# GNN edge attention on one core: the loop's stores of sums and scores issued by ScalarE instead of SyncE

## What was changed

ScalarE issues both stores. That of the sums of group c-9 stands at the end of turn c, behind the second copy into `e_agg` and ahead of the copy into `e_qkt`; that of the scores copied in the turn before stands between the second copy into `e_agg` and the write of `e_zr`. ScalarE makes one turn more, and waits at the end for all stores. SyncE's loop is now the loads alone. The waits on the rings' stores are as before.

```diff
--- before.py
+++ after.py
@@ -39,7 +39,6 @@
 NW = 3 * HC + F + 2 * HC
 UNROLL = 12
 PEEL = 24
-STORE_LAG = 12
 
 
 def edge_attention(nc, a, out):
@@ -976,21 +975,7 @@
                         sp.wait_ge(s_qx, n - QR + 1)
                     for j in range(TILES):
                         sp.dma_start(qw[:, k, j, :], t["q_rank"][bass.ds(first[j], P), :]).then_inc(s_q[k], 16)
-                x = c - STORE_LAG
-                if is_group(x, loop):
-                    n, k = UNROLL * i + x, x % AG
-                    sp.wait_ge(s_ags, 2 * n + 2)
-                    sp.dma_start(t["sums_d"][bass.ds(GE * n, GE), :].rearrange("(r j) c -> r (j c)", j=TILES),
-                                 agg[:, k, :, :].rearrange("p j c -> p (j c)")).then_inc(s_sst[k], 16)
-                if is_batch_end(x, loop):
-                    b, kb, ng = batch(x, i), (x // BATCH) % 2, groups_in(x, loop)
-                    sp.wait_ge(s_qktc, b + 1)
-                    sp.dma_start(t["qk_d"][:, bass.ds(BE * b, GE * ng)].rearrange("h (t e) -> t h e", e=P), qkt[0:H * TILES * ng, kb, :]).then_inc(s_qst[kb], 16)
-            every(sp, body, GROUPS + STORE_LAG)
-            for k in range(AG):
-                sp.wait_ge(s_sst[k], 16 * len(range(k, GROUPS, AG)))
-            for k in range(2):
-                sp.wait_ge(s_qst[k], 16 * len(range(k, BATCHES, 2)))
+            every(sp, body, GROUPS + 1)
 
         @block.tensor
         def _(pe):
@@ -1150,6 +1135,11 @@
                         act.wait_ge(s_zw, n)
                     nc.scalar.activation(zln[:], zs[:, x % 2, :, 0:2 * H], ACT.Ln, bias=t["eps_c"][:, 0:1], scale=1.0 / D).then_inc(s_zl, 1)
                 copy_sums(c - 9, i, loop, 1)
+                x = c - 10
+                if is_batch_end(x, loop):
+                    b, kb, ng = batch(x, i), (x // BATCH) % 2, groups_in(x, loop)
+                    act.wait_ge(s_qktc, b + 1)
+                    act.dma_start(t["qk_d"][:, bass.ds(BE * b, GE * ng)].rearrange("h (t e) -> t h e", e=P), qkt[0:H * TILES * ng, kb, :]).then_inc(s_qst[kb], 16)
                 x = c - 7
                 if is_group(x, loop):
                     n = UNROLL * i + x
@@ -1160,13 +1150,22 @@
                     nc.scalar.activation(zr[:, x % 2, :, :], zln[:, :, 0:2 * H:2], ACT.Exp, scale=-0.5).then_inc(s_zr, 1)
                     nc.scalar.activation(zw[:, x % 2, :, :, 0], zln[:, :, 1:2 * H:2], ACT.Exp, scale=-0.5).then_inc(s_zw, 1)
                 x = c - 9
+                if is_group(x, loop):
+                    n, k = UNROLL * i + x, x % AG
+                    act.wait_ge(s_ags, 2 * n + 2)
+                    act.dma_start(t["sums_d"][bass.ds(GE * n, GE), :].rearrange("(r j) c -> r (j c)", j=TILES),
+                                  agg[:, k, :, :].rearrange("p j c -> p (j c)")).then_inc(s_sst[k], 16)
                 if is_batch_end(x, loop):
                     b, kb, ng = batch(x, i), (x // BATCH) % 2, groups_in(x, loop)
                     act.wait_ge(s_qkt, b + 1)
                     if loop or x // BATCH >= 2:
                         act.wait_ge(s_qst[kb], 16 * (2 * i + (x // BATCH) // 2))
                     nc.scalar.activation(qkt[0:H * TILES * ng, kb, :], misc[0:H * TILES * ng, 0:P], ACT.Copy).then_inc(s_qktc, 1)
-            every(act, body, GROUPS + 9)
+            every(act, body, GROUPS + 10)
+            for k in range(AG):
+                act.wait_ge(s_sst[k], 16 * len(range(k, GROUPS, AG)))
+            for k in range(2):
+                act.wait_ge(s_qst[k], 16 * len(range(k, BATCHES, 2)))
 
         @block.gpsimd
         def _(pool):
```

## The program it belongs to

```python
q, k, v = (layer_norm(einsum('nf,hfd->hnd', x_node, W), g, b) for W, g, b in ...)
ke, ve  = (layer_norm(einsum('ef,hfd->hed', x_edge, W), g, b) for W, g, b in ...)
rel_k = layer_norm(concatenate([ke, k[:, src]], -1) @ relk_W + relk_b, relk_g, relk_beta)
qk = sum(q[:, dst] * rel_k, -1) / 4.0
m = segment_max(qk.T, dst); se = segment_sum(exp(qk.T - m[dst]), dst); lse = log(se) + m
rel_v = layer_norm(concatenate([ve, v[:, src]], -1) @ relv_W + relv_b, relv_g, relv_beta)
logw = qk - lse.T[:, dst]
agg = segment_sum(transpose(logw[..., None] * rel_v, (1, 0, 2)), dst)
z = layer_norm(relu(agg @ z_W + z_b), z_g, z_beta)
return layernorm(x + z.reshape(N, -1))
```

## Baseline

| | us |
|---|---|
| median of 3 runs | 3510.17 (3508.84 to 3512.82) |
| profiled execution, its own time | 3508.91 |
| its span in the trace | 3507.2 |
| VectorE busy (DVE) | 3161.7 (90%) |
| TensorE matmuls busy (PE) | 2854.2 (81%) |
| GpSimd busy (POOL) | 2584.2 (74%) |
| ScalarE busy (ACT) | 2315.6 (66%) |
| edge loop | from about 450 to 3060 |

### One profiled run, no edit

How to read it: one execution, slowest core, us unless ns; L and a number is a source line. 1 busy time by engine, 2 the same in 40 slices (tenths; PEclk the granted TensorE clock), 3 DMA queues, 4 the chain that set the end, 5 groups by cost and what they waited for, 6 DMA issues and landing times. The chain is left out here.

```text
span 3507.2 us, 75782 instructions
## 1 busy us (share of the span) xinstructions
PE 2854.2 (81%) x18540; PEld 2480.9 (71%) x18540; DVE 3161.7 (90%) x4303; ACT 2315.6 (66%) x5262; POOL 2584.2 (74%) x1988
## 2 busy tenths in 40 slices
PE   1344799999999999999999999999999999710443
PEld 1222688888888888888888888888888888610322
DVE  5545699999999999999999999999999999879666
ACT  0024588788788878878887887888888788602322
POOL 1527788888888888888888888888888888426376
PEclk6578899999999999999999999999999999955555
DMA  7143688888888888888888888888888888541322
GB/s 80 36 57 110 180 251 249 250 247 250 247 247 249 249 250 248 247 250 245 250 248 249 249 249 249 245 250 249 249 250 247 250 246 249 186 122 20 101 82 74
DMA packets 693669, 723.63 MB, mean 206 GB/s; under 512 B 126678, under 2 KB 587787, under 8 KB 693225
## 3 DMA queue, kind: packets, MB, share of 16 engines
q1 hardware_dynamic: 598630, 505.57, 46.6%
q0 software_dynamic: 84896, 211.67, 23.0%
q10 hardware_dynamic: 10084, 5.73, 1.2%
HBM read 483.77 MB, written 238.10 MB: 206 GB/s over the span
## 5 line engine op out<-in xcount | busy, mean ns | idle before, releaser
L1192 POOL DMA_INDIRECT e_rows<-node_table,e_gcol x1564 | 2180.3, 1394 | 481.8 <-issue 478.8
L1015 PE MATMUL banks<-w_edge,e_eat 128*128 128x240 f32 x6256 | 1398.9, 367 | 2.6 <-DVE e_p L1260 2.6
L1015 PEld LDWEIGHTS banks<-w_edge,e_eat 128*128 128x128 f32 x6256 | 1180.6, 190 | 113.3 <-DVE e_p L1260 11.7
L1008 PE MATMUL banks<-e_h,e_oh 128*128 128x256 f32 x3128 | 826.5, 387 | 8.1 <-ACT e_agg L1093 4.2
L1243 DVE TENSOR_REDUCE e_zs<-e_z 128x96 f32<-128x1440 f32 x391 | 646.3, 1653 | 0.3
L1008 PEld LDWEIGHTS banks<-e_h,e_oh 128*128 128x128 f32 x3128 | 533.9, 191 | 52.1 <-DVE e_h L1268 5.1
L1093 ACT ACTIVATE e_agg<-banks 128x512 f32<-128x512 f32 x782 | 465.0, 595 | 104.4 <-PE banks L1008 104.4
L1278 DVE TENSOR_REDUCE e_yvar<-e_ysq 128x64 f32<-128x960 f32 x391 | 448.4, 1147 | 39.6 <-ACT e_ysq L1123 39.6
L1260 DVE TENSOR_TENSOR e_p<-banks,e_yr 128x960 f32<-128x960 f32 x391 | 449.1, 1149 | 5.0 <-PE banks L1015 5.0
L1268 DVE TENSOR_TENSOR e_h<-e_p,e_zw 128x960 f32<-128x960 f32 x391 | 449.5, 1150 | 0.1
L1208 DVE TENSOR_TENSOR e_p<-e_p,e_rows 128x960 f32<-128x960 f32 x391 | 449.5, 1150 | 0.0
(11 more groups left out here) (332 smaller groups left out, 2737.1 us busy)
## 6 DMA issues: line engine op xcount, KB each, us to landing
tile_sums<-e_agg SPq DMA_DIRECT2D x391, 512.0 KB
e_q<-q_by_rank SPq DMA_DIRECT2D x1564, 96.0 KB
e_ea<-in_edge_attr SPq DMA_DIRECT2D x390, 256.0 KB
e_rows<-node_table,e_gcol POOLq DMA_INDIRECT x1564
edge_qk<-e_qkt SPq DMA_DIRECT2D x130, 48.0 KB
edge_lse<-m_lse SPq DMA_DIRECT2D x24, 256.0 KB
node_table<-n_tb SPq DMA_DIRECT2D x24, 240.0 KB
m_x<-edge_qk SPq DMA_DIRECT2D x3, 1792.0 KB, 21.0
```

What stands on the lines that cost most here:

```text
L1008: last = nc.tensor.matmul(agg_ps[:, (j % 2) * AW:(j % 2 + 1) * AW], oh[:, x % OR, j, :], hh[:, x % HR, j, :, :, :].rearrange("p h s d -> p ...
L1015: last = nc.tensor.matmul(out_ps[:, j // 2, (j % 2) * 2 * HC:(j % 2 + 1) * 2 * HC], eat[:, x % 4, j * P:(j + 1) * P], t["w_edge"][:, at:at ...
L1192: g.indirect_dma_start(out=rows[:, k, j, :], out_offset=None, in_=table, in_offset=bass.IndirectOffsetOnAxis(ap=gcol[:, kb, at:at + 1].bit ...
```

## Expected

The prediction took VectorE to set the loop's pace. The loop gives 0 and the drain adds 1 us: 3510.2 + 1 = 3511 us, range 3505 to 3530.

## Timing with the edit

Slower: a run takes 2.7% more time than it did.

The changed kernel takes 3606.45 us (median of 8 runs, 3601.09 to 3614.33) against 3510.95 us for the kernel before (3508.84 to 3514.83): ratio 1.0274, 95% interval 1.0262 to 1.0285. It is slower by 96 us. The forecast was 3511 us. The traces put the loss into the hardware loop: from the end of its first turn to the end of its last, 29 turns of 12 groups, ScalarE takes 2470.5 us against 2372.0 before, 98.5 us of the 101 by which the two profiled executions differ (3609.67 and 3508.91 us).

What follows compares the result with a forecast made beforehand.

Steps and rivals of the forecast that it cites:

- account of the stores: ScalarE's loop: issuing stores takes 1.97 us in three groups, against some 4 us in which it is idle there.
- VectorE sets the pace of the loop: Loop, 1500 to 2000 us: VectorE busy for all 500.00 us, ScalarE 400.90, TensorE 489.71; the change takes no work from VectorE.
- the first falls into a wait for TensorE: Sums store, 0.35 us, lands where ScalarE waits anyway: 0.72 us before copying e_oht, 0.82 us before e_qkt.
- 1.37 us of slack: Time from the end of ScalarE's e_zr write to VectorE's read, against 0.92 us for the scores store ahead of it.
- so the loop gives 0: Loop: ScalarE reaches the next e_oht some 0.6 us late, its next idle times take that back; change in time 0.
- The strongest way to slower: Loop: e_qkt copy 0.3 us later, TensorE almost without reserve; 130 batches x 0.3 us give 3549 us; chance of slower 0.22.
- The drain: After the loop: the last sums store stands ahead of the last score copy, adding an estimated 1 us.

Runs made afterwards that it cites:

- 369: Kernel before with 50 waits' worth of idle instructions added to ScalarE's loop body, no store moved: 3579.47 us, ratio 1.0186.

## Looking back

### Why the prediction was wrong

Its account of the stores holds as long as the loop isn't fetched anew. It held that VectorE sets the pace of the loop; that issuing costs ScalarE about 0.35 us for a sums store and 0.92 us for a scores store; that the first falls into a wait for TensorE and the second has 1.37 us of slack ahead of the write of e_zr; and that the loop therefore gives 0. After the change the issues take 0.34 and 0.83 us. With all stores on ScalarE but its loop moved by 74 idle instructions ahead of it (waits for a count that was reached long ago), the kernel took 3518.10 us against 3514.24, a ratio of 1.0008 (0.9998 to 1.0017), with VectorE busy for 500.00 of 500 us and 29 turns of the loop in 2371.9 us against 2372.0.

The step that failed is the sum itself, "so the loop gives 0". It counted what the new instructions do on ScalarE, and not that they are instructions: 49 more in the body of the hardware loop (319 to 368), and 21 more ahead of it. The main cause of the measured 96 us is instruction fetch at the jump back. The trace shows 183 instruction packets on queue q14 where there were 38, five of 8 KB in each turn of twelve groups, and ScalarE standing still for some 4.9 us between the last copy of one turn (e_qkt) and the first of the next (e_oht), against 0.56 before. That makes VectorE wait 3.18 us a turn: x 29 = 92 us. Two runs show that the stop needs no store, and that the stores cost nothing without the stop. With every store left on SyncE and nothing but 40 idle instructions put ahead of ScalarE's loop, the kernel before took 3568.30 us (ratio 1.0150) with the same 183 packets. With the stores on ScalarE and 74 such instructions ahead, there were 38 packets and no loss. With 40 instead of 74 the loss was there in full, 3618.46 us.

What decides is place as much as length. A packet of 8 KB holds about 128 instructions, one stretch of the program (later packets of a turn start 121 to 137 instructions apart, in the medians of the four kernels 124 to 135). Bodies of 319 and of 368 instructions that touch three such stretches stayed in the buffer; bodies of 319, 368 and 369 that touch four didn't. The change moved the end of the body from some 360 instructions behind the start of a stretch to some 432, over the 3 x 128 = 384 of three stretches. By this count there had been room for some 24.

The Trainium skill, "Runtime: NRT & Kernel Launch", section "Instruction fetch mechanics", says that a taken branch whose target is outside the window of two pages forces a DMA fetch of the target page before execution goes on. By that rule the loss has its mechanism, and the trace agrees on the stop: after the change the first packet of a turn starts 3.2 us behind the jump, with nothing but the branch executed, and ScalarE's next instruction follows 4.9 us behind the jump, 1.4 us after that packet has ended (medians). A second packet starts when some 12 instructions have been executed. The section gives 32 KiB, 512 instructions in blocks of 256, for an engine like this one. Here packets were of 8 KB, some 128 instructions apart, and a body of 319 instructions was lost when it touched four such stretches; on the size of the block the measurement decides. The 32 KiB aren't contradicted: a body of four stretches draws five packets a turn, so one seems to be fetched ahead of the code in use, and four packets of 8 KB with one of them ahead leave three for the loop. That is an argument from the count; no run isolates it.

The strongest way to slower that the prediction named, a later copy of e_qkt that holds up TensorE, didn't happen: TensorE waited 30.3 / 71 = 0.43 us for it, as before. The drain (1 us forecast) wasn't measured by itself.

The stores do have a share once the stop is there. The stop alone cost 54 us (kernel before, 40 idle instructions ahead), with the stores it cost 96. Per turn VectorE is idle for 1.59 us in the one and 3.18 in the other. Two things differ in the traces: ScalarE's gap at the jump is 4.09 us in the one and 4.86 in the other, as the first packet starts 2.5 us behind the jump in the one and 3.2 in the other; and in the catching up behind the stop the scores store (0.84 us) stands ahead of the very write of e_zr that VectorE is waiting for. These two, 0.77 and 0.84 us, add up to about the difference of 1.59 us; that they are its causes is argued from the timeline and not isolated, and why the packet starts later is open.

GpSimd's busy time fell from 2584.2 to 2160.5 us with the change. That is a consequence: its gathers of k and v rows came to wait for VectorE (353.5 us in 1500), and with the stores on ScalarE and the loop moved by 74 instructions it was 2584.1 us again. The fall is that of a gather's own time, 1394 to 1123 ns in the mean; why it fell is open.

### What to carry to other kernels

A change that adds instructions to an engine's hardware loop, waits and DMA issues too, has a price that its durations don't show: look at the instruction packets of the DMA section, before and after, and at idle time put down to "issue" ahead of the body's first instruction. With bodies of 319 and 368 instructions its place counted as well as its length; here 74 idle instructions ahead of the changed loop brought the ratio from 1.0274 back to 1.0008, and 40 ahead of the unchanged one cost 1.5%. So any comparison of two versions of such a kernel should first make sure that neither of them fetches its loop anew, or the difference may come from code placement and not from the change.

### What the runs showed of the hardware that was not expected

- ScalarE's instructions come in packets of 8 KB, about 128 instructions each (starts 121 to 137 apart). A loop body that touches three of them causes no instruction traffic (38 packets in the whole kernel, none in 29 turns of the loop); one that touches four causes five packets in every turn: one in the stop at the jump, one some 12 instructions later, three on the way. Measured with bodies of 319, 368 and 369 instructions.
- A jump back whose target is gone cost ScalarE 4.0 to 4.9 us from the branch to the next instruction, against 0.24 us when it is there.
- Such stops, 29 of them, cost the kernel 1.5% with the stores on SyncE and 2.7% with them on ScalarE, where the stop was 0.8 us longer and ScalarE had more to do behind it.
